# A graph network on one core: POOL's lead over the scores held to three groups, and the hops' lead limit from the third group

### What does this kernel compute?

```python
edge_index = jnp.stack([src, dst])
# layer 0: three hops
spmm = lambda z: segment_sum(edge_weight[:, None] * z[col], row, N)      # row = src, col = dst
x = _layernorm(x + (x @ W0 + spmm(x) @ W1 + spmm(spmm(x)) @ W2 + ...) / sqrt(d))
# layers 1, 2 and 3: attention over edges
scores = ...                      # layer 1: q[dst] . k[type, src];  layer 2: att . leaky_relu(x_l[src] + x_r[dst])
                                  # layer 3: q[src] . k[dst] / sqrt(D)
m = segment_max(scores, seg);  ex = exp(scores - m[seg]);  a = ex / segment_sum(ex, seg)[seg]
x = _layernorm(x + segment_sum(a * v[...], ...) ...)
```

### Which lines change?

In a hop POOL now waits from group 3 on, by the formula that held from group 16 on. In the softmax passes it takes another wait ahead of the ring's: for n-3 groups scored, from group 4 on; in layer 2, the one pass with `loops`, for n-7 groups from group 8 to group 23, and for n-3 from group 24 on. Each wait comes with a semaphore increment.

```diff
@@ hop, gpsimd @@
             for n in range(GU):
                 s = n % RING
-                if n >= RING:
+                if n >= 3:
 
                     pool.wait_ge(summed, n - RING + 2 + NBLK // G + SLOTS)
                     pool.sem_inc(running, 1)
@@ softmax_pass @@
     hots = lag + 2
+    fill = 3 if loops is None else 7
     ring = lag + 1 if values_at is not None else RING if ringed else 4
@@ softmax_pass, gpsimd @@
             for n in range(GU if ringed else GROUPS):
                 s = n % ring
+                if n > fill:
+
+                    pool.wait_ge(scored, n - (fill if n < 3 * wg else 3))
+                    pool.sem_inc(running, 1)
                 if n >= ring:
 
                     pool.wait_ge(weighed if at else scored, n - ring + 1 + (NBLK // G if ringed else 0))
```

### Where does the old version spend its time?

One profiled execution on the slowest core, in us unless ns is written; L12 is line 12 of the kernel. 1 busy time (PEld: TensorE's weight loads), 2 busy tenths in 40 slices (PEclk: granted clock), 3 DMA queues, 4 the chain that ended last, 5 costly groups with the idle time before them and its releaser, 6 DMA issues. The chain is left out here.

```text
span 9747.7 us, 169378 instructions
## 1 busy us (share of the span) xinstructions
PE 6420.5 (66%) x37679; PEld 5598.7 (57%) x37680; DVE 6536.3 (67%) x22687; ACT 2118.4 (22%) x6216; POOL 6974.1 (72%) x7417
## 2 busy tenths in 40 slices
PE   7777655547676667639305667767776688876666
PEld 5666544436665566634104666556665588865665
DVE  7555566668776777736305888877777566667777
ACT  5222100001111111112101222232222222223333
POOL 7777777767777777777776777457774577757775
PEclk7555555556655665569656888889999655567777
DMA  0000022222222122234304333222222422223433
GB/s 25 2 2 2 19 53 53 53 61 53 53 53 62 51 53 53 53 78 152 91 2 92 104 104 104 80 52 55 55 55 50 103 54 54 54 67 108 108 108 98
DMA packets 436020, 614.60 MB, mean 63 GB/s; under 512 B 176561, under 2 KB 312069, under 8 KB 435109
## 3 DMA queue, kind: packets, MB, share of 16 engines
q0 software_dynamic: 257024, 486.93, 19.5%
q1 hardware_dynamic: 178305, 119.49, 4.3%
q10 hardware_dynamic: 292, 3.41, 0.1%
HBM read 520.17 MB, written 89.19 MB: 63 GB/s over the span
## 5 line engine op out<-in xcount | busy, mean ns | idle before, releaser
L1149 PE MATMUL hop_sums<-hop_rows,hop_weighted 128*128 x4992 | 1167.9, 407 | 1024.4 <-SPq L1285 646.1
L1098 POOL DMA_INDIRECT hop_rows<-hops,k_src_gather x1568 | 1480.0, 944 | 486.6 <-issue 469.4
L1149 PEld LDWEIGHTS hop_sums<-hop_rows,hop_weighted 128*128 128x128 f32 x4992 | 1004.6, 299 | 1130.8 <-issue 1130.4
L1470 POOL DMA_INDIRECT l_pass_rows<-left_table,k_dst_other x832 | 795.4, 956 | 432.9 <-issue 245.2
L1965 POOL DMA_INDIRECT l_weigh_rows<-row_table,l_weigh_ring x832 | 787.6, 947 | 318.5 <-issue 211.4
L1470 POOL DMA_INDIRECT l_pass_rows<-related,k_dst_typed x832 | 786.6, 945 | 312.5 <-issue 235.0
L1470 POOL DMA_INDIRECT l_pass_rows<-key_table,k_src_gather x784 | 741.1, 945 | 373.7 <-issue 231.3
L728 POOL DMA_INDIRECT src_sorted<-src_scatter_records,src_scatter_places x784 | 750.8, 958 | 260.7 <-issue 180.8
L1320 POOL DMA_INDIRECT dst_sorted<-rec,dst_places x768 | 751.0, 978 | 237.2 <-issue 237.2
L1098 POOL DMA_INDIRECT hop_rows<-in_x,k_src_gather x784 | 739.8, 944 | 247.8 <-issue 234.6
L1183 DVE TENSOR_SCALAR hop_weighted<-k_numbers,k_src_place,src_weight 128x128 f32<-128x128 f32 x2496 | 850.4, 404 | 13.6 <-issue 8.7
(11 more groups left out here) (468 smaller groups left out, 16978.8 us busy)
## 6 DMA issues: line engine op xcount, KB each, us to landing
related<-l_tables_rows SPq DMA_DIRECT2D x50, 1024.0 KB, 4.5
hop_rows<-hops,k_src_gather POOLq DMA_INDIRECT x1568
l_pass_rows<-related,k_dst_typed POOLq DMA_INDIRECT x832
l_pass_rows<-left_table,k_dst_other POOLq DMA_INDIRECT x832
l_weigh_rows<-row_table,l_weigh_ring POOLq DMA_INDIRECT x832
src_sorted<-src_scatter_records,src_scatter_places POOLq DMA_INDIRECT x784, 2.1
hop_rows<-in_x,k_src_gather POOLq DMA_INDIRECT x784, 2.5
dst_sorted<-rec,dst_places POOLq DMA_INDIRECT x784
```

The source lines that it names most:

```text
L1098: nc.gpsimd.indirect_dma_start(rows[:, s * G + g, :], None, table_in, bass.IndirectOffsetOnAxis(ap=o.gather[:, c:c + 1], axis=0),).then_in ...
L1149: last = nc.tensor.matmul(sums[:, b, g, :], weighted[:, s % SLOTS, g, :], rows[:, bass.ds(slots[g], 1), :], start=True, stop=True)
L1470: nc.gpsimd.indirect_dma_start(rows[:, s, g, :], None, table, bass.IndirectOffsetOnAxis(ap=index[:, c:c + 1], axis=0),).then_inc(got[s], 16)
```

### How fast was the old version?

| | |
|---|---|
| time, median of 3 (lowest to highest) | 9717.91 us (9716.64 to 9727.64) |
| profiled execution: its own time, its span | 9749.39 us, 9747.7 us |
| busy share of the span | POOL 72%, DVE 67%, PE 66%, ACT 22% |
| DMA | 0.2 to 0.4 of the 16 engines in the passes, mean 63 GB/s |
| hop gathers (L1098), median of one; idle before them | 944 ns; "issue" 704.1 us in 2311 times, PE hop_sums 11.9 us in 39 times |
| hop 0's 784 gathers, first to last start | 1167.3 to 2144.8 us |
| PE in the hops, waiting for rows (SPq L1285) | 646.1 us in 389 times |
| layer 1's pass: first gather, first scores | 5177.57 us; 5190.57 us + 0.69 us |
| layer 2's pass: first gather, first scores | 6418.61 us; 6429.99 us + 0.70 us |
| layer 3's pass: POOL's wait for scores at group 16 | 9.34 us, until 7686.87 us |
| layer 3's pass: last gather, last scores | 8585.72 us + 0.94 us; 8609.93 us + 0.69 us |

### What was expected?

POOL's gathers were taken to set the pace where the change acts, with losses only at stage starts. Hops 31 us plus layer 3's pass 12 us made 43 us, so 9761 us, 8 times in 10 between 9735 and 9785.

### Did it help?

Run time went up by 0.59%.

| | before | after |
|---|---|---|
| time, median (lowest to highest) | 9726.02 us (9716.64 to 9732.15, 8 runs) | 9781.39 us (9770.68 to 9788.08, 8 runs) |
| profiled execution: its own time, its span | 9749.39, 9747.7 us | 9781.78, 9780.1 us |
| ratio, 95% interval | | 1.0059 [1.0048, 1.0070] |

The kernel became 55 us slower; the interval is 47 to 68 us. The time of before is here the median of eight runs, 8 us above that of the first three.

A forecast was written before the change was run, and what follows sets the result against it.

The forecast's parts named there:

- The hops: Layer 0's hops: POOL, held at group 3 until the first sums end, loses 16.1, 12.5 and 2.9 us, 31 us together.
- The step that nothing gives it back: Hops: later sums follow faster than POOL, so each loses once; its end waits for rows, so the 31 us stay.
- Layer 3's pass: Group 4 waits 30 us for first scores; 9.3 lost anyway, gathers end 21 us later, partly absorbed: 12 us.
- Layers 1 and 2: Their softmax passes: first scores precede group 4 or 8, then the ring's wait for weighed values is tighter: no cost.
- The semaphore pairs: POOL's gathers: a pair costs nothing visible, as gathers behind one have the same 0.30 us in front as others.
- The strongest way to the other side: At the starts: undisturbed VectorE and TensorE reach first sums and scores earlier, later stages absorb the rest: about 9715 us.

### Why was the prediction right, and short mainly in one term?

**The cause.** A hop of layer 0 and layer 3's softmax pass open with a time in which POOL already gathers while the other engines are not ready. In a hop VectorE finishes other work and clears two arrays of 128x6272 (5.29 us each) before its first weighted matrices; it comes to the clears 15.6, 12.2 and 2.7 us after the first gather of hops 0, 1 and 2. In layer 3's pass SyncE issues 34 transfers before it signals the first rows. In the kernel before POOL used this time for a lead of up to 16 groups. The change allows three groups (four in layer 3's pass), and POOL stands still for 16.9, 12.8 and 3.7 us in the hops and for 24.7 us in layer 3's pass, where it stood still for 9.0 us before: 49 us more than before. POOL, at 1.25 us a gather, sets the length of the hops, where nothing gives the time back, and nearly sets that of layer 3's pass. The kernel became 55 us slower (9781.39 against 9726.02 us, ratio 1.0059 [1.0048, 1.0070]).

**That it is the holds** is shown three times over. With 623 of the 635 new waits but no new hold the kernel took 9724.47 us, that of before 9725.0 us. With the holds and 51 of the new waits it took 9777.64 us. With holds 43 us longer it took 43 us more than the changed kernel, 9824.37 us, though this difference is known only to some 20 us.

**The hops.** The prediction took as the loss of each hop the time from the moment at which the first limited group was due to the end of the first sums: 16.1, 12.5 and 2.9 us, 31 us. The holds in the trace are 16.9, 12.8 and 3.7 us, as POOL resumes 0.8 us after the sums have ended, which the prediction left out for lack of a hold to read it from. With the hops' waits alone the kernel took 9762.08 us, 33 us by the ratio (21 to 45). The step that nothing gives it back, since each hop ends waiting for rows, was right: TensorE waited 646.1 us for rows in the hops before and 676.1 us after.

**Layer 3's pass** is the step that missed in size. The prediction had POOL lose 30 us at group 4, less 9 us lost anyway at group 16, 21 us net, and let nearly half be absorbed at the end of the pass, where the scores of before end 24 us after the last gather: 12 us. The hold came out shorter, 24.7 us, as the first scores came 43 us after the first gather instead of 49. The absorption is there in the traces: 16 us instead of 24 us between last gather and last scores, and 9.3 us of the 15.7 us arrive by which the hold exceeds that of before. In the timed runs it hardly is: with layer 3's hold alone the kernel took 9744.37 us, 18 us over 9726.4 us (interval 11 to 28), and with all the passes' waits 28 us more (17 to 40). The kernel with all the holds, 9777.64 us, lies 16 us over the one with the hops' alone. 33 and 19 us make 52, and 55 were measured. The best single figures, 18 to 19 us, make the term of 12 us too small by 6 to 8 us; its own interval still holds 12, that of all the passes' waits does not.

**What stays open** is how much of layer 3's hold is paid, and why traces and timed runs differ here. From the pass's first gather to that of the weighing pass, the profiled executions took 1054.0, 1046.3 and 1049.1 us in the three kernels without the hold, and 1063.3, 1052.8, 1054.4 and 1067.6 us in the four with it as the change has it, 10 us more in the mean, where the timed runs have 16 to 28 us. The start of the pass varies by itself: SyncE's 32 small transfers took between 23.9 and 31.4 us from one profiled kernel to the next, with and without the hold, the first scores came 38 to 50 us after the first gather, and one of the kernels without the hold did not stop at group 16 either, where the other two stood still for 9.0 and 9.6 us. Nor are the profiled executions typical: that of the kernel before took 9749.39 us, more than any of its timed runs (9744.07 us at most), and those of the other kernels lie between 7 us below and 16 us above their medians, in no order that goes with layer 3's hold. So a pair of traces cannot settle the term. Nothing was run on this.

**Layers 1 and 2** were predicted to cost nothing, since the first scores end well before the first new wait and the ring's own wait is the tighter one afterwards. The kernel with the new waits and no new hold, which has all of theirs, took the time of before; in the traces the two passes became 1.8 and 2.9 us shorter, which is within what unchanged stages move by (3.1 us ahead of hop 0).

**The semaphore pairs** were predicted to be free, since gathers behind one had the same 0.30 us in front as the others. That was right: 623 of them with no new hold moved the time by -0.5 us.

**The strongest way to the other side**, consumers that set up faster when POOL is quiet, did not come. The first sums ended 31.07, 27.42 and 17.90 us after the first gather of hops 0, 1 and 2 before, and 31.10, 27.44 and 17.90 us after. The granted TensorE clock was 0.681 in both profiled executions. In layer 3's pass the first scores started after 49, 40 and 50 us in three kernels without the new hold, and after 38 to 46 us in five with it; that overlaps, and the holds outweigh it in every timed run.

The Trainium skill, Perfetto Trace Analysis, section Optimization Strategy, advises to look for the gaps on the engine that a stretch is bound by and for the semaphore that ends them. Here that reading fits: the four gaps on POOL are 58 us, 49 us more than the one gap of before, and the change cost 55 us (47 to 68).

Of the 43 us between 9717.91 and the predicted 9761 us, the term that was short is mainly layer 3's. The measured 9781 us is 20 us above the forecast, of which 8 us lie in the time of before, and 12 us in the terms.

### What carries over to other kernels?

When an engine with a fixed rate sets a stage's length, let it run ahead while the others set up: in the hops here, where the consumers wait for its rows to the end, each microsecond for which a lead limit stopped it before the first consumer was ready was added to the time. The price could be read from the trace before, as the consumer's first end minus the moment at which the first limited group was due (31 us, against 33 us measured, of which 0.8 us a hold is the resuming). Look at the steady state separately: there a tighter or doubled wait that was already met cost nothing that showed. An end of a stage at which consumers lag may absorb part of a delay, but a pair of traces is too little to count on it.

### What did the runs show of the hardware?

POOL's descriptor writing stopped behind VectorE operations with two operands in SBUF. In layer 2's pass of before, the addition of a bias to x and the gather that starts with it stand so in the timelines of VectorE and POOL:

```profile
6479.60 6.80 DVE L1689 TENSOR_TENSOR k_x<-k_x,k_bias 128x6400 f32<-128x6400 f32 x1
```

```profile
6479.64 7.59 POOL L1470 DMA_INDIRECT l_pass_rows<-left_table,k_dst_other  x1 [0.30 <-issue]
```

7.59 us instead of the median 0.944 us, and in the kernel after the same pair takes 6.80 and 7.83 us. A fill of 128x7072 by VectorE, 5.95 us at 6490.85 us in the same pass, left the gathers beside it at 0.94 to 0.95 us. The smaller additions in SBUF of the same pass (l_right added to l_total, 128x1280, 1.47 to 1.48 us) stretched one gather each, to between 1.45 and 2.02 us.

The Trainium skill, SBUF — State Buffer, section "SBUF: two separate sides", describes an exclusive lock on a port pair that VectorE and GpSimd share, which a VectorE operation with two SBUF inputs takes against a GpSimd operation that reads SBUF. The 6.80 us operation and the 7.59 us gather, which takes its row numbers from k_dst_other in SBUF, agree with it.

A wait that is already met costs POOL nothing visible between gathers: 623 more of them moved the time by -0.5 us (interval of the ratio 0.9990 to 1.0008), while POOL resumes from a wait that really holds it 0.8 us after the end of the instruction that releases it.
